# Routed expert tiles of 256 rows with the up weights standing in the array

### What does this kernel compute?

```python
def _expert(x, w_up, w_down):
    h = jax.nn.gelu(jnp.einsum('bsh,hf->bsf', x, w_up), approximate=False)   # H 128, F 512
    return jnp.einsum('bsf,fh->bsh', h, w_down)
shared_out = _expert(x, shared_up[0], shared_down[0])
probs = jax.nn.softmax(jnp.einsum('bsh,he->bse', x, router_w), axis=-1)
top_k_prob, top_k_idx = jax.lax.top_k(probs, 2)
gates = jnp.einsum('bsk,bske->bse', top_k_prob, jax.nn.one_hot(top_k_idx, 8))
for e in range(8):
    routed_out = routed_out + gates[..., e:e + 1] * _expert(x, routed_up[e], routed_down[e])
return shared_out + routed_out + x
```

### What does the change do?

The routed rows are worked in pairs of tiles, 256 rows of one expert, 39 pairs. The up product is made with the weights standing in the array and the rows moving, so the hidden units come out already turned and the four turnings of a tile are gone. ScalarE scales one of the four partial results of a pair; VectorE keeps the other three. Two shared batches go first and six follow the routed pairs; all routed results are added by VectorE, four of the eight batches between the last shared batches. The buffers move with the new sizes: the six slots of rows, each of two tiles as before, now hold one pair each.

```diff
+PAIR = 2 * P
+PAIRS = (TOP * TOKENS + E * (PAIR - 1)) // PAIR
-SLOT_TILES = TOP * NT + E
+SLOT_TILES = 2 * PAIRS
-SHARED_FIRST = 4
+SHARED_FIRST = 2
 SLOT_PAIRS = 6
...
-        tile_hidden = pw[:, 2:4, :]
-        slot_y = pw[:, 1, :].rearrange("p (i d) -> p i d", i=4)
+        tile_hidden = area[:, 2 * SLOT_PAIRS * ROW:2 * SLOT_PAIRS * ROW + 4 * F].rearrange("p (i f) -> p i f", i=2)
+        slot_y = pw[:, 2:4, :].rearrange("p i q -> p (i q)").rearrange("p (i d) -> p i d", i=8)
...
-            for q in range(SLOT_TILES // 2):
+            for q in range(PAIRS):
                 rows_in(q)
...
-            for k in range(SLOT_TILES):
+            for k in range(PAIRS):
                 pool.wait_ge(add_ok, done_tile(k))
-                gp.indirect_dma_start(routed_y.ap(), bass.IndirectOffsetOnAxis(
-                    ap=slot_x[:, k % (2 * SLOT_PAIRS), D + 1:D + 2].bitcast(I32), axis=0), slot_y[:, k % 4, :], None
-                    ).then_inc(d_sent[k // 2 % SLOT_PAIRS], 16)
-            for b in range(4):
-                pool.wait_ge(d_y[b], 16)
-                pool.wait_ge(add_ok, done_shared(b))
-                here = x[:, KB * b:KB * b + KB, :]
-                link(gp.tensor_tensor(here, here, y_in[:, b, :, 0, :], ALU.add))
-                gp.tensor_tensor(here, here, y_in[:, b, :, 1, :], ALU.add).then_inc(sum_ok, 1)
+                for t in range(2):
+                    gp.indirect_dma_start(routed_y.ap(), bass.IndirectOffsetOnAxis(
+                        ap=slot_x[:, 2 * (k % SLOT_PAIRS) + t, D + 1:D + 2].bitcast(I32), axis=0), slot_y[:, 2 * (k % 4) + t, :], None
+                        ).then_inc(d_sent[k % SLOT_PAIRS], 16)
...
             def tile_gelu(k):
                 act.wait_ge(up_ps, at_tile(k))
                 if k >= 2:
-                    act.wait_ge(turned_ps, k - 1)
-                nc.scalar.activation(tile_hidden[:, k % 2, :], banks[k % 2], ACT.Gelu, scale=1.0 / W_SCALE).then_inc(hid_ok, 1)
+                    act.wait_ge(h_lo_ok, at_tile(k - 2))
+                nc.scalar.activation(tile_hidden[:, k % 2, :].rearrange("p (i f) -> p i f", i=2), ring[k % 2][:, :, :],
+                                     ACT.Gelu, scale=1.0 / W_SCALE).then_inc(hid_ok, 1)
...
+            def tile_scale(k):
+                act.wait_ge(first_ok, k + 1)
+                nc.scalar.activation(slot_y[:, 2 * (k % 4) + 1, :], banks[4 + k % 2][:, 3 * D:4 * D], ACT.Identity,
+                                     scale=slot_x[:, 2 * (k % SLOT_PAIRS) + 1, D:D + 1]).then_inc(scaled_ok, 1)
...
-            for i in range(-3, SLOT_TILES - 2):
-                if i + 3 < SLOT_TILES:
-                    tile_gelu(i + 3)
-                if i + 2 >= 0:
+            for i in range(-3, PAIRS):
+                if 0 <= i + 2 < PAIRS:
+                    tile_gelu(i + 2)
                     tile_hi(i + 2)
-                if i + 5 < SLOT_TILES:
+                if i + 5 < PAIRS:
                     rows_hi(i + 5)
+                if i >= 0:
+                    tile_scale(i)
...
             def tile_out(k):
...
+                y, gate_of = slot_y[:, 2 * (k % 4), :], slot_x[:, 2 * (k % SLOT_PAIRS), D:D + 1]
+                products = banks[4 + k % 2]
+                link(vec.tensor_scalar(y, products[:, D:2 * D], gate_of, None, ALU.mult))
+                vec.scalar_tensor_tensor(y, products[:, 0:D], gate_of, y, ALU.mult, ALU.add).then_inc(first_ok, 1)
+
+            def tile_out_second(k):
+                y, gate_of = slot_y[:, 2 * (k % 4) + 1, :], slot_x[:, 2 * (k % SLOT_PAIRS) + 1, D:D + 1]
+                dve.wait_ge(scaled_ok, k + 1)
+                vec.scalar_tensor_tensor(y, banks[4 + k % 2][:, 2 * D:3 * D], gate_of, y, ALU.mult, ALU.add).then_inc(add_ok, 1)
+
+            def combine(b):
+                dve.wait_ge(d_y[b % 4], 16 * (b // 4 + 1))
+                here = x[:, KB * b:KB * b + KB, :]
+                link(vec.tensor_tensor(here, here, y_in[:, b % 4, :, 0, :], ALU.add))
+                vec.tensor_tensor(here, here, y_in[:, b % 4, :, 1, :], ALU.add).then_inc(sum_ok, 1)
...
-            for i in range(-3, SLOT_TILES):
+            for i in range(-3, PAIRS):
                 if i == -2:
                     shared_add(SHARED_FIRST - 1)
                 if i >= 0:
                     tile_out(i)
-                if 0 <= i + 2 < SLOT_TILES:
+                if 0 <= i + 2 < PAIRS:
                     tile_lo(i + 2)
-                if i + 5 < SLOT_TILES:
+                if i + 5 < PAIRS:
                     rows_lo(i + 5)
+                if i >= 0:
+                    tile_out_second(i)
...
             def rows_turned(k):
-                if k % 2 == 0:
-                    q = k // 2
-                    pe.wait_ge(d_rows[q % SLOT_PAIRS], 16 * (q // SLOT_PAIRS + 1))
+                pe.wait_ge(d_rows[k % SLOT_PAIRS], 16 * (k // SLOT_PAIRS + 1))
                 if k >= 2:
                     pe.wait_ge(rt_lo_ok, k - 1)
-                transpose(banks[6 + k % 2][:, 0:P], slot_x[:, k % (2 * SLOT_PAIRS), 0:D], ident[:, :]).then_inc(rt_ps, 1)
+                for t in range(2):
+                    last = transpose(banks[6 + k % 2][:, t * P:(t + 1) * P], slot_x[:, 2 * (k % SLOT_PAIRS) + t, 0:D], ident[:, :])
+                last.then_inc(rt_ps, 1)
...
             def tile_up(k):
...
-                for i, (hw, hx) in enumerate(HALVES):
-                    last = mm(banks[k % 2], slot_xT[:, k % 4, hx, :], w_blocks[:, bass.ds(first_of[k], FC), hw, :],
-                              start=(i == 0), stop=(i == 2))
+                for c in range(FC):
+                    to = ring[k % 2][:, c // 2, c % 2 * PAIR:c % 2 * PAIR + PAIR]
+                    for i, (hw, hx) in enumerate(HALVES):
+                        last = mm(to, w_blocks[:, bass.ds(first_of[k] + c, 1), hw, :], slot_xT[:, k % 4, hx, :],
+                                  start=(i == 0), stop=(i == 2))
...
-            find_expert(0)
-            for i in range(-3, SLOT_TILES):
+            for i in range(-3, PAIRS):
                 if i == -2:
                     down(SHARED_FIRST - 1)
-                if i + 3 < SLOT_TILES:
-                    tile_up(i + 3)
-                if i + 4 < SLOT_TILES:
-                    find_expert(i + 4)
-                if 0 <= i + 2 < SLOT_TILES:
-                    tile_turned(i + 2)
+                if 0 <= i + 2 < PAIRS:
+                    tile_up(i + 2)
+                if i + 3 < PAIRS:
+                    find_expert(i + 3)
                 if i >= 0:
                     tile_down(i)
-                if i + 5 < SLOT_TILES:
+                if i + 5 < PAIRS:
                     rows_turned(i + 5)
```

More of the change, by code:

```diff
@@ L116, in at_shared @@
 def at_shared(n, c=FC - 1):
-    return FC * n + c + 1 + (SLOT_TILES if n >= SHARED_FIRST else 0)
+    return FC * n + c + 1 + (PAIRS if n >= SHARED_FIRST else 0)
 def at_tile(k):
@@ L125, in done_shared @@
 def done_shared(n):
-    return n + 1 + (SLOT_TILES if n >= SHARED_FIRST else 0)
+    return n + 1 + (PAIRS if n >= SHARED_FIRST else 0)
 def done_tile(k):
@@ L208, in program @@
         slot = by_tile(NT * E)
-        steps_i, steps = route_area(512, SLOT_TILES).bitcast(I32), route_area(584, SLOT_TILES)
+        steps_i, steps = route_area(512, PAIRS).bitcast(I32), route_area(584, PAIRS)
         placed = route_area(656, NT * E + E)
-        owner = route_area(656, SLOT_TILES)
+        owner = route_area(656, PAIRS)
         in_tiles, tiles, sum1, sum2, ends = (route_area(920 + E * i, E) for i in range(5))
@@ L215, in program @@
         sidx, dest, gate = choice[:, 0].bitcast(I32), choice[:, 1].bitcast(I32), choice[:, 2]
-        emap = wout[:, 0:SLOT_TILES].bitcast(I32)
+        emap = wout[:, 0:PAIRS].bitcast(I32)
         earlier = mask_q[:, :, :].rearrange("p k q -> p (k q)").bitcast(F32)[:, 0:P]
@@ L253, in program @@
         consts = sem("consts")
-        ready = sem("ready")
         wready = sem("wready")
@@ L298, in program @@
         rt_ps, rt_hi_ok, rt_lo_ok, sum_ok = (sem(n) for n in ("rt_ps", "rt_hi_ok", "rt_lo_ok", "sum_ok"))
-        turned_ps = sem("turned_ps")
+        first_ok, scaled_ok = sem("first_ok"), sem("scaled_ok")
         w_hi_ok, w_lo_ok, x_hi_ok, x_lo_ok = (sem(n) for n in ("w_hi_ok", "w_lo_ok", "x_hi_ok", "x_lo_ok"))
@@ L315, in program @@
         slot_x = area[:, 0:2 * SLOT_PAIRS * ROW].rearrange("p (i w) -> p i w", i=2 * SLOT_PAIRS)
-        tile_split = area[:, 2 * SLOT_PAIRS * ROW:2 * SLOT_PAIRS * ROW + 3 * F].bitcast(F16).rearrange("p (i s f) -> p i s f", i=3, s=2)
-        tile_hidden = pw[:, 2:4, :]
-        slot_xT = pw[:, 0, :].bitcast(F16).rearrange("p (i s q) -> p i s q", i=4, s=2)
-        slot_y = pw[:, 1, :].rearrange("p (i d) -> p i d", i=4)
+        tile_hidden = area[:, 2 * SLOT_PAIRS * ROW:2 * SLOT_PAIRS * ROW + 4 * F].rearrange("p (i f) -> p i f", i=2)
+        tile_split = big[:, 5120:5120 + 6 * F].bitcast(F16).rearrange("p (i s f) -> p i s f", i=3, s=2)
```

(74 more changed lines are left out.)

### What did one profiled run look like?

The page is one execution under the profiler, slowest core; times in us unless marked ns, Lnnn a source line. Parts: engine busy times, 40 slices in busy tenths (PEclk is TensorE's granted clock), DMA queues, the critical chain, the costliest instruction groups (busy, mean ns, idle before and its releaser), DMA issues.

```text
span 1258.0 us, 23121 instructions
## 1 busy us (share of the span) xinstructions
PE 1078.2 (86%) x8386; PEld 457.5 (36%) x8386; DVE 899.6 (72%) x1414; ACT 769.0 (61%) x1134; POOL 416.9 (33%) x627
## 2 busy tenths in 40 slices
PE   2668888888876996649889999999999999999995
PEld 1513333233322443522223222232322224677764
DVE  4457667776673788297888888888888752677777
ACT  1136656665645113355658888888888667677764
POOL 2013333332324930210024544243434230244454
PEclk9559999998988997557889999999999999999998
DMA  6941071101101511110030403121212123122217
GB/s 164 195 61 36 26 61 60 60 27 35 60 2 34 167 67 62 55 34 2 6 88 16 112 19 102 28 84 43 72 39 77 35 76 102 29 69 69 69 50 201
DMA packets 95420, 81.68 MB, mean 65 GB/s; under 512 B 21072, under 2 KB 87888, under 8 KB 95312
## 3 DMA queue, kind: packets, MB, share of 16 engines
q1 hardware_dynamic: 76304, 70.12, 21.0%
q0 software_dynamic: 4352, 8.99, 2.1%
q10 hardware_dynamic: 14656, 1.11, 1.4%
HBM read 37.84 MB, written 33.69 MB: 57 GB/s over the span
## 4 chain that ended last, share of the span: by engine, by line
PE 67%; DVE 23%; issue 4%; ACT 3%; DMA 2%; ACTq 1%; SPq 0%; DVEq 0%; POOL 0%
PE av L1544 15%; DVE mx L1106 12%; PE ring L1510 9%; PE ring L1462 6%; PE ring L1498 5%; PE ring L1634 4%; PE ring L1701 4%; PE misc L1406 3%; PE ring L1710 3%; PE ring L1722 2%; PE misc L1363 2%; PE av L1349 2%; DMA qst<-mrow 2%; DVE parts L1057 2%; PE misc L1389 2%
## 5 line engine op out<-in xcount | busy, mean ns | idle before, releaser
L1106 DVE TENSOR_REDUCE mx<-ring 128x2 f32<-128x1024 f32 (+2 forms) x448 | 504.4, 1146 | 147.5 <-PE ring L1462 144.9
L834 ACT ACTIVATE probs<-ring 128x1024 f32<-128x1024 f32 (+1 forms) x448 | 427.7, 963 | 231.3 <-PE ring L1498 121.2
L1544 PE MATMUL av<-probs,wx 128*32 128x512 f32 (+3 forms) x2048 | 240.2, 554 | 3.0 <-ACT av_s L704 1.9
L1498 PE MATMUL ring<-qst,kst 32*128 32x512 f16 (+3 forms) x1024 | 172.6, 356 | 66.0 <-DVE mx L1106 55.9
L514 POOL TENSOR_SCALAR_AFFINE_SELECT probs<-probs 128x256 f32<-128x256 f32 x256 | 101.4, 408 | 292.0 <-ACT probs L834 290.9
L1462 PE MATMUL ring<-kst,qst 32*128 32x128 f16 (+3 forms) x1408 | 170.4, 312 | 3.7 <-DVE mx L1106 3.5
L1510 PE MATMUL ring<-lp,fold 128*64 128x512 f16 x1024 | 164.6, 402 | 0.0
L1462 PEld LDWEIGHTS ring<-kst,qst 32*128 32x128 f16 x1408 | 52.3, 94 | 208.2 <-issue 168.1
L619 POOL DMA_INDIRECT routed_y<-pw,probs x72 | 69.7, 968 | 99.9 <-DVE pw L1298 97.8
L599 POOL TENSOR_TENSOR big<-big,lp_hi 128x512 f16<-128x512 f32 x32 | 37.3, 1165 | 172.3 <-ACT lp_hi L749 172.3
L1498 PEld LDWEIGHTS ring<-qst,kst 32*128 32x128 f16 x1024 | 43.5, 92 | 122.6 <-DVE mx L1106 100.3
(11 more groups left out here) (216 smaller groups left out, 1548.3 us busy)
## 6 DMA issues: line engine op xcount, KB each, us to landing
qk_parts<-parts SPq DMA_DIRECT2D x48, 256.0 KB, 2.7
qst<-qk_parts SPq DMA_DIRECT2D x64, 128.0 KB, 2.6
kst<-qk_parts SPq DMA_DIRECT2D x64, 128.0 KB, 2.6
probs<-slot_rows SPq DMA_DIRECT2D x36, 130.0 KB
slot_rows<-w_rows SPq DMA_DIRECT2D x1, 4644.0 KB, 32.7
weight_halves<-lp SPq DMA_DIRECT2D x8, 512.0 KB, 3.0
lp<-lp_hi SPq DMA_DIRECT2D x16, 256.0 KB, 3.8
lp<-big SPq DMA_DIRECT2D x16, 256.0 KB, 4.4
```

The lines of the kernel that those rows point to most:

```text
L834: nc.scalar.activation(dst, src, ACT.Exp, scale=1.0 / (QK_SCALE * QK_SCALE)).then_inc(a["exp_ok"], 1)
L1106: vec.tensor_reduce(dst, src, AX.X, ALU.max).then_inc(a["m_ok"], 1)
L1498: return mm(pair[:, h, to], kst[rows[h], i, k], qst[rows[h], i, q], **flags)
L1544: mm(av[32 * j:32 * j + 32, q:q + width], vexp[:, b % 2, kb, HG * g + j, :], t[:, h, at:at + width], start=quad == 0, stop=quad == NI[l] / ...
```

### What were the times without the change?

| what | value |
|---|---|
| time, median of 3 executions (lowest, highest) | 1260.81 us (1258.52, 1261.6) |
| the profiled execution: its time, its span | 1259.81 us, 1258.0 us |
| mean granted TensorE clock of its span | 0.911 of full speed |
| TensorE (PE) busy | 1078.2 us, 86% |
| VectorE (DVE) busy | 899.6 us, 72% |
| ScalarE (ACT) busy | 769.0 us, 61% |
| GpSimd (POOL) busy | 416.9 us, 33% |
| 1100 to 1120 us, inside the routed stage: PE, DVE, ACT, POOL busy | 20.00, 15.22, 14.50, 9.80 us |
| the same stretch: granted clock, share of the DMA engines | 1.00, 0.26 |

### Faster or slower?

Slower: a run takes 10.5% more time than it did.

| | before | after |
|---|---|---|
| median (executions) | 1259.66 us (4) | 1388.88 us (4) |
| lowest, highest | 1255.36, 1261.6 us | 1383.58, 1392.3 us |
| span of the profiled execution | 1258.0 us | 1384.2 us |

The ratio is 1.1045, with a 95% interval of 1.1012 to 1.1078: slower by about 130 us, within the forecast range.

What follows compares the result with a forecast made beforehand. The prediction took the slot-refill loop, 8.1 us a pair, to bound the routed stage, lasting 292 us instead of 146. 1260 + 146 - 6 for shared batches, plus 2 for refilling, gave 1402 us, range 1360 to 1435.

Steps and rivals of the forecast that it cites:

- TensorE alone: Routed stage: without the four turnings of a tile, TensorE takes 2.9 us a pair, about 115 us for 39 pairs.
- the loop: Routed stage: finish, two scatters, load, turn, split, finish; 8.1 us a pair, binding 33 times, 267 us.
- The second scatter: In the loop: 0.99 us for the first scatter, then 2.28 us from the second's start to the next load's issue.
- the load: In the loop: loading the rows of a pair takes about 2.7 us, by 128 KB taking 2.6 us.
- the two splits of the turned rows: In the loop: both splits take 0.85 us for 256 columns; the loop's hand-overs add 0.2 us.
- The rest of the routed stage: Ten us before the first bound pair and 15 for the last five; whole stage 292 us instead of 146.
- The shared batches: Stretch of four batches shrinks by about 6 us, as GpSimd no longer adds beside VectorE's splits.
- refilling: Six shared batches: 2 us added for refilling them.
- The strongest other way: Scatters and loads under way hide the loop; TensorE bounds at 2.9 us a pair, kernel near 1232 us; faster 0.07.

### Why was the prediction right?

The change made the kernel slower, 1388.88 us against 1259.66 us, because a buffer's refill became a loop of latencies that every pair of tiles has to go round. The six slots for rows each held two tiles of 128 rows before and the rows were turned five tiles ahead; after, a slot holds one pair and the rows are turned five pairs ahead. So the rows of pair i+5 need the slot of pair i-1, which is free only after that pair's results are scattered; and VectorE, in its program order, splits the rows of pair i+5 before it finishes pair i. The traced pair takes 7.72 us, 33 times, where TensorE alone needs 2.85 us. With twelve slots instead of six the kernel took 1222.35 us: the loop cost 166.5 us. The work was the same in that run; GELU's output lay in other memory to make room, and every two slots shared a semaphore. Neither can be the main reason: turning the rows one pair later, with the six slots as they were, brought back 99.6 us in a single execution. Without the loop the change is a gain: the kernel before took 1255.68 us beside the run with twelve slots, 33 us more.

Point by point:

- TensorE alone was forecast to need about 2.9 us a pair, as the four turnings of a tile are gone. That held: 2.85 us with twelve slots, the engine busy for 40.00 of 40 us. Two tiles took 3.9 us before. The routed stage with twelve slots is 112.6 us against 146.3.
- The loop was forecast at 8.1 us a pair, 33 times. The mechanism and the count held; the price was 0.4 us too high, 13 us in all. The second scatter starts 1.27 us after the first (0.99 forecast, from the busy time alone: the 0.30 us of issue between two scatters was not counted); the load takes 2.1 to 2.2 us (2.7 forecast); the two splits of the turned rows take 0.75 us with their hand-overs (1.05 forecast).
- The rest of the routed stage was forecast at ten us before the first pair and 15 for the last five. Measured: 10.4 us from the first up product to the first scatter, and 11.8 us from the last bound pair's scatter to the shared batches, whose products need not wait for the last scatters. So the stage grew by 130.5 us where 146 was forecast.
- The shared batches were forecast to gain 4 us: 6 because GpSimd's adds no longer stretch VectorE's splits, less 2 for refilling. With the last adds they lost 3.1 us. The splits are no longer stretched (0.694 us at most), but then TensorE binds at 5.27 us a batch, against 6.71 us before, and the last batches gain only some 2 us by estimate. The two first batches take 16.5 us where two of four took about 11: behind two batches TensorE comes to the first row-turnings sooner, waits there for 2.3 us, and runs the second down product in 4.3 us instead of 2.7, at a granted clock of 0.60.
- That the forecast of 1402 us came within 13 us of the 1389 us measured is in part luck: the 7 us by which the shared batches missed were made up by the stretch ahead of them, which came out 7.4 us shorter without a reason in the forecast.
- The strongest other way, 1232 us, was that the scatters and loads under way hide the loop. Its engine-bound time was right, as twelve slots show, but six slots do not hide it.

What the runs corrected is the picture of the loop. There are two ways round: the short one through VectorE's split (7.72 us from one pair to the next), and a longer one through TensorE, which waits in order at the late rows and so delays the next pair's products. Undoing that order alone, on VectorE and ScalarE, so that a pair is finished before new rows are split, brought only 24 us (1365.09 us in a single execution): the long way then closes every two pairs, in 13.63 us. With the distance (slots less pairs turned ahead) raised from one to two, by a seventh slot (1284.23 us) or by turning the rows one pair later in the same six slots (1289.25 us), the long way sets the pace, 13.0 us for three pairs where it was traced (the means were 4.66 and 4.78 us a pair), and not half of the short way, by which I had expected about 1265 us. One longer round, of 16.1 us, was traced to a later landing of the scatter and a lower granted clock; what makes the landing later was not tried. The lower granted clock, 0.78 in the loop, that is 1.2 GHz for part of the time, comes with the loop and is not its cause: TensorE stands some 3 us at each load before it goes on, and with twelve slots, where it never stands, the clock is 1.00, 2.4 GHz throughout. It costs little while the short way binds, where only the turning lies on TensorE, and 2 us in a turn of the long way (4.65 us of up and down products, where those of a pair took 2.63 us at 2.4 GHz with twelve slots).

The two DMA steps are over half of the loop: 2.24 us from the second scatter's start to its landing, for 64 KB, and 2.1 to 2.2 us for the load of 130 KB. The Trainium skill, DMA: Bandwidth & Descriptors, in Anatomy of one DMA — SWDGE (gpsimd) path, gives a DMA that GpSimd issues a fixed cost of about 2.0 us beside the moving of its bytes, and puts most of it on the confirmation that the last byte has landed. The scatter's 2.24 us agree with that in size; which part of them is the confirmation no run here shows.

### What carries over to other kernels?

When a tile is made larger and the slots stay the same in number and bytes, recount the distance: slots less steps ahead is the number of steps in which a slot has to be finished, stored and refilled. With a distance of one, one step has to cover the whole of that latency.

To know the pace beforehand, follow a slot's round through every engine's program order and sum the latencies. Divide each way round by the number of steps that it moves forward, and take the slowest. Here the short way moves forward by the distance, and the long one by one step more, because an engine that stands in order at a late load delays the work of the step behind it. At distance one the short way binds (7.72 us a pair, against 13.63 / 2 = 6.8 by the long way, as traced where a pair was finished first); at distance two the long way does (13.0 / 3 = 4.3 us, against 7.72 / 2 = 3.9).

If all engines and the DMA are partly idle and each waits for the next one round the ring, look at the distance before the instructions: one more slot was worth 105 us here, and one step less ahead 100 us.

### What did the hardware show that I had not expected?

Two indirect scatters that are ready together start 1.27 to 1.28 us apart, 0.97 us of work and 0.30 us of issue. So a pair costs GpSimd 2.55 us (the last pairs with twelve slots stood 2.54 to 2.63 us apart), close to TensorE's 2.85 us.

In the chains traced, a scatter landed 2.24 us after its start where GpSimd then waited for the next pair, and 3.0 to 4.3 us after it with seven slots or with the rows turned four pairs ahead, where the next pair's scatters often followed without a wait. That the one makes the other was not tried.

And the part ahead of the shared batches moved by several us between kernels in which its code is the same: the first shared product stood at 1047.4 to 1053.5 us in the profiles of the change and its four variants, and at 1055.0 us in the profile before. In the stretch of 300 to 400 us the granted clock was 0.86 in the profile before and in the variant that stood at 1053.5 us, and 0.91 to 0.92 in the three that stood at 1047.4 to 1048.2 us. Why it differs was not tried.
